# Per-engine instruction orders from a list scheduler, in a causal attention with a second "geometric" softmax and a ternary top-k layer

**Profiler page.** How to read it: one execution, slowest core, us unless ns; L and a number is a source line. 1 busy time by engine, 2 the same in 40 slices (tenths; PEclk the granted TensorE clock), 3 DMA queues, 4 the chain that set the end, 5 groups by cost and what they waited for, 6 DMA issues and landing times.

```text
span 965.7 us, 12678 instructions
## 1 busy us (share of the span) xinstructions
PE 810.1 (84%) x4916; PEld 417.4 (43%) x4916; DVE 578.8 (60%) x1139; ACT 417.8 (43%) x657; POOL 152.6 (16%) x162
## 2 busy tenths in 40 slices
PE   1677995779999997999999976889899999899643
PEld 0364554534444442543444423345445445344333
DVE  5467376675567776456587844536656654655652
ACT  0102440004543424462143352378787678676430
POOL 4000022000002002000020000200232423222443
PEclk9756797557999897998699897899899899799965
DMA  5000000000000000000000002000000000000000
GB/s 153 0 1 6 2 1 1 0 1 6 1 1 1 1 1 8 1 1 1 1 1 1 1 8 75 14 1 1 7 12 7 6 7 12 6 6 6 6 7 17
DMA packets 12436, 9.40 MB, mean 10 GB/s; under 512 B 5778, under 2 KB 11794, under 8 KB 12371
## 3 DMA queue, kind: packets, MB, share of 16 engines
q1 hardware_dynamic: 12242, 8.49, 3.0%
q0 software_dynamic: 128, 0.07, 0.1%
HBM read 5.80 MB, written 2.10 MB: 8 GB/s over the span
## 4 chain that ended last, share of the span: by engine, by line
PE 55%; DVE 13%; ACT 9%; issue 5%; DMA 1%; SPq 1%; POOL 0%; DVEq 0%; POOLq 0%; ACTq 0%
PE acc L1027 20%; PE side L925 10%; ACT probs L552 5%; PE scores L1006 5%; DVE piece_max L745 4%; PE scores L1009 3%; PE scores L1013 2%; PE side L984 2%; PE side L962 2%; PE side L976 2%; PE side L977 1%; PE side L963 1%; PE side L904 1%; DVE h_split L868 1%; PE side L909 1%
## 5 line engine op out<-in xcount | busy, mean ns | idle before, releaser
L552 ACT ACTIVATE probs<-scores 128x1024 f32<-128x1024 f32 (+3 forms) x320 | 275.9, 897 | 403.9 <-PE scores L1013 205.5
L745 DVE TENSOR_REDUCE piece_max<-side 128x1 f32<-128x512 f32 (+3 forms) x320 | 184.4, 607 | 79.5 <-PE side L925 47.4
L1027 PE MATMUL acc<-probs,v_nat 128*32 128x512 f32 (+3 forms) x1280 | 163.7, 585 | 12.0 <-DVE o_raw L770 8.0
L925 PE MATMUL side<-k_stack,q_stack 96*128 96x512 f32 (+3 forms) x320 | 148.0, 513 | 18.6 <-DVE piece_max L745 13.4
L1027 PE MATMUL acc<-probs,ones 128*32 128x512 f32 (+3 forms) x1280 | 159.6, 572 | 0.0
L1006 PE MATMUL scores<-q_stack,k_stack 98*128 98x512 f32 (+3 forms) x320 | 103.3, 423 | 17.3 <-DMA q_stack<-maxima 13.9
L925 PEld LDWEIGHTS side<-k_stack,q_stack 96*128 96x128 f32 x320 | 69.3, 226 | 104.9 <-DVE piece_max L745 77.4
L1006 PEld LDWEIGHTS scores<-q_stack,k_stack 98*128 98x128 f32 x320 | 56.8, 205 | 62.9 <-issue 30.8
L1009 PE MATMUL scores<-q_geo,k_geo 5*128 5x512 f32 (+3 forms) x320 | 66.1, 493 | 7.5 <-ACT probs L552 5.2
L1027 PEld LDWEIGHTS acc<-probs,ones 128*32 128x32 f32 x1280 | 36.6, 115 | 65.8 <-issue 63.4
L868 DVE TENSOR_TENSOR h_split<-side,h_split 128x512 fp32r<-128x512 f32 x32 | 20.9, 687 | 62.2 <-ACT h_split L588 61.8
(11 more groups left out here) (166 smaller groups left out, 1068.3 us busy)
## 6 DMA issues: line engine op xcount, KB each, us to landing
res<-in_L_attn_x_dram SPq DMA_DIRECT2D x4, 512.0 KB, 7.0
out_dram<-res SPq DMA_DIRECT2D x16, 128.0 KB, 1.7
z_work<-in_L_ffn_W_syn_dram SPq DMA_DIRECT2D x1, 1024.0 KB, 5.2
z_work<-in_L_ffn_W_out_dram SPq DMA_DIRECT2D x1, 1024.0 KB, 4.8
k_geo<-geo_split SPq DMA_DIRECT2D x24, 8.0 KB
q_geo<-geo_split SPq DMA_DIRECT2D x24, 8.0 KB
w_qkv<-in_L_attn_Wq_dram SPq DMA_DIRECT2D x1, 256.0 KB, 4.4
tables<-in_cos_table_dram SPq DMA_DIRECT2D x1, 256.0 KB, 4.6
```

Source lines behind the costliest of these rows:

```text
L552: nc.scalar.activation(probs[:, slot % 2, pair, :, off:], scores[:, pair, :, off:], ACT.Exp, scale=ATT_SCALE if kind == 0 else 1.0).then_i ...
L745: free(nc.vector.tensor_reduce(piece_max[:, h, p:p + 1], pt[:, 0:ncol], AX.X, ALU.max), a)
L925: last = nc.tensor.matmul(pt[:, 0:ncol], q_stack[0:STK, b, h, col:col + P], k_stack[0:STK, h // HG, CHUNK * p:CHUNK * p + ncol], start=Tru ...
L1027: last = nc.tensor.matmul(acc[D * h:D * h + D, 0 if k == "values" else 1, off:], lhs, probs[:, slot % 2, h // 2, h % 2, off:], start=first ...
```

**Old kernel.**

| | before |
|---|---|
| median of 3 runs | 963.46 us (953.23 to 963.8) |
| the profiled execution | 967.53 us, span 965.7 us |
| TensorE matmuls busy | 810.1 us (84%), 4916 |
| TensorE weight loads busy | 417.4 us (43%) |
| VectorE busy | 578.8 us (60%) |
| ScalarE busy | 417.8 us (43%) |
| GpSimd busy | 152.6 us (16%) |
| mean granted TensorE clock | 0.853 |

**Task.**

```python
def _L0_attn_ref(x, Wq, Wk, Wv, Wo, head_scales):      # 8 heads, 2 key/value heads, DH = 32
    q, k, v = ...                                       # x @ Wq, x @ Wk, x @ Wv, by heads
    q = _apply_rope(q, cos, sin); k = _apply_rope(k, cos, sin)
    scores = jnp.einsum('bhtd,bhsd->bhts', q, k) * scale
    scores = jnp.where(causal, scores, NEG)
    out = jax.nn.softmax(scores, axis=-1) @ v
    qp = jnp.einsum('bhtd,hd->bht', q[..., :3], dirs)
    kp = jnp.einsum('bhsd,hd->bhs', k[..., :3], dirs)
    geo = jnp.where(causal, qp[..., :, None] * kp[..., None, :], NEG)
    geo_out = jax.nn.softmax(geo, axis=-1) @ v
    out = out + scales * (geo_out - out)
    return out.transpose(0, 2, 1, 3).reshape(Bn, Tn, Cn) @ Wo

def _L0_ffn_ref(x, W_syn, b_syn, W_out, b_out, gamma, beta):   # N = 1024
    z = x_flat @ ternary_quant(W_syn).T + b_syn
    k = max(1, int(N * 0.1))
    thresh = jax.lax.top_k(z, k)[0][:, -1:]
    hidden = jnp.where(z >= thresh, jax.nn.relu(z), 0.0)
    out = hidden @ ternary_quant(W_out).T + b_out
    return layernorm(x + out, gamma, beta)
```

**Modification.** The planner is new. Each piece of work has an engine, a duration, what it depends on and a rank; every flow of an engine is a queue, and the planner takes, over all engines, the piece that can start first (ties within 120 ns by rank). Each engine then has a list of its own. A side unit takes whichever of the two banks is free first. Other parts:

- `z_buf`, `work`, `junk`, `xnT` and `rot` are buffers of their own; the ternary weights are fetched at the start, and the ternary layer's units no longer stand behind the last chunk's preparation and maxima.
- The score mask matmuls are gone: on diagonal blocks GpSimd zeroes the triangle of the exponentials (`cut`), between the exponential and the value matmuls. In the maxima, a VectorE instruction adds the mask while it reduces the diagonal piece.
- The geometric scores contract over 10 rows instead of 5 (the other group's rows are zero in `q_geo`), with `k_geo` half the size.
- `xn`, the copies of `xnT`, half of `q_nat`, `k_stack`, the high parts, the transposed weights and the sums of absolute weights go from VectorE to ScalarE; `geo_prod`, `geo_nat` and two products of the geometric maxima to GpSimd.
- Values and sums of a block are one piece of the plan.

```diff
+    def add(flow, eng, rank, key, ns, after=(), mode=None, empties=None):
+        op[key] = (eng, ns, tuple(after), mode, empties)
+        ranks[key] = rank
+        queue.setdefault((eng, flow), []).append(key)
...
+                for p in range(c + 1):
+                    cols = CHUNK if p < c else (t % TPC + 1) * P
+                    unit("S", 2 * c + 1, ("S", t, h, p), 25 + 0.41 * cols, [("q_in", t, h // HG), ("k_in", t)])
+                    add("S", "dve", 1, ("red", t, h, p), 152 + 1.045 * cols + (20 if p == c else 0), [("unit", "S", t, h, p)],
+                        empties=("S", t, h, p))
...
+    for t in range(NT):
+        unit("z", 6.5, ("xsT", t), 220, [("xn", t)])
...
+            unit("z", 6.5, ("z", t, half), 1180, [("xs_lo", t)] + ([("w_put", 0, 3), ("b_split",)] if t == 0 else []))
+            add("z", "act", 1, ("z", t, half), 800, [("unit", "z", t, half)]
+                + ([("hide", t - 3)] if t >= 3 else [("w_put", 1, 3), ("b_split",)]), empties=("z", t, half))
+        for i in range(3):
+            add("sign", "act", 3, ("sign", t, i), 1900, [("z", t, 0), ("z", t, 1)] if i == 0 else [("sign", t, i - 1)])
+        add("pick", "dve", 5, ("pick", t, 0), 1750, [("sign", t, 2)] + [("unit", "hT", t - 1, 1)] * (t > 0))
...
+            add("score", "pe", 12, ("score", c, g, kind, j, pair), (475 if kind == 0 else 225) * share + 15, first + old,
+                "full" if kind == 0 else "rows")
+            add("exp", "act", 0, ("exp", c, g, kind, j, pair), 170 + 855 * share, [("score", c, g, kind, j, pair)]
+                + ([("vs",) + slots[n - 2]] if n >= 2 else []))
+            if j >= TPC * c:
+                add("cut", "pool", 0, ("cut", c, g, kind, j, pair), 440, [("exp", c, g, kind, j, pair)])
+        e = epilogues.index((c, g, kind))
+        add("vs", "pe", 13, ("vs", c, g, kind, j), 60 + 1700 * share,
+            [("cut" if j >= TPC * c else "exp", c, g, kind, j, PAIRS - 1)]
...
+        first = min(b[0] for b in best)
+        close = [b for b in best if b[0] <= first + SLACK and b[3] == min(best)[3]]
+        start, rank, key, eng, flow, ns, m = min(close, key=lambda b: (b[1], b[0]))
...
-        z_work = sb("z_work", [P, 2, N])
-        z, work = z_work[:, 0], z_work[:, 1]
-        z_buf = [z, tables[:].rearrange("p a t d -> p (a t d)"), head_rows[:].rearrange("p a n -> p (a n)")]
+        z_buf = sb("z_buf", [P, 3, N])
+        w_raw = z_buf[:, 0:2].rearrange("p a n -> p (a n)")
+        work = sb("work", [P, N])
...
+                if k == "cut":
+
+                    c, g, kind, j, pair = a
+                    at = (j - TPC * c) * P
+                    tri = probs[:, slot_no[(c, g, kind, j)] % 2, pair, :, at:at + P]
+                    pool.wait_ge(probs_ready, score_no[a] + 1)
+                    nc.gpsimd.affine_select(out=tri, in_=tri, compare_op=ALU.is_ge, fill=0.0, base=0,
+                                            pattern=[[0, 2], [1, P]], channel_multiplier=-1).then_inc(cut_ready, 1)
...
+                    if p < t // TPC:
+                        free(nc.vector.tensor_reduce(piece_max[:, h, p:p + 1], pt, AX.X, ALU.max), ("S",) + a)
+                    else:
+                        ncol = (t % TPC + 1) * P
+                        free(nc.vector.tensor_tensor_reduce(pt[:, 0:ncol], pt[:, 0:ncol], tail_mask[:, CHUNK - ncol:], 1.0, -3.0e38,
+                                                            ALU.add, ALU.max, piece_max[:, h, p:p + 1]), ("S",) + a)
...
-                        last = nc.tensor.matmul(pt[:, 0:ncol], q_stack[0:STK, b, h, col:col + P],
-                                                k_stack[0:STK, h // HG, CHUNK * p:CHUNK * p + ncol], start=True, stop=full)
-                        if not full:
-                            last = nc.tensor.matmul(pt[:, col:col + P], ident_r[:], mask_r[:, 1], start=False, stop=True)
...
-                    if diagonal:
-                        for i in range(2):
-                            last = nc.tensor.matmul(scores[:, pair, i, off:off + P], ident_r[:], mask_r[:, 0], start=False, stop=True)
```

More of the change, by code:

```diff
@@ L88, in build_plan, with unit @@
[L88 to L93, removed]
+    op, queue, ranks = {}, {}, {}
+    def add(flow, eng, rank, key, ns, after=(), mode=None, empties=None):
+        op[key] = (eng, ns, tuple(after), mode, empties)
+        ranks[key] = rank
+        queue.setdefault((eng, flow), []).append(key)
+    def unit(flow, rank, name, ns, after=()):
+        add(flow, "pe", rank, ("unit",) + name, ns, after, "full")
@@ L129, in build_plan @@
[L129 to L152, removed]
-                continue
[L154 to L167, removed]
-                continue
[L169 to L208, removed]
@@ new lines, in build_plan @@
+        for t in tiles:
+            for h in range(H):
+                for p in range(c + 1):
[3 more added lines that the diff above has]
+                        empties=("S", t, h, p))
+            add("S", "dve", 1, ("mx", t), 180, [("unit", "mT", c - 1)] * (c > 0 and t == tiles[0]))
@@ new lines, in build_plan @@
+        add("geo", "pool", 3, ("geo_max", c), 2650, [("scan", c)])
+        add("geo", "dve", 3, ("geo_top", c), 1830, [("geo_max", c)] + [("geo_dma", c - 1)] * (c > 0))
+        add("geo", "sp", 1, ("geo_dma", c), 8000, [("geo_top", c), ("geo_lo", c), ("geo_hi", c), ("fill",)]
+            + ([("vs", c - 2, G - 1, 1, TPC * (c - 1) - 1)] if c >= 2 else []))
+    add("fill", "pool", 2, ("fill",), 7100)
+    for m in range(2):
+        if m:
+            add("w", "sp", 0, ("w_next",), 500, [("w_cut", 0)])
+        add("w", "act", 1, ("w_abs", m), 2000, [("w_next",) if m else ("w_in", 0)])
+        unit("w", 0, ("wsum", m), 60, [("w_abs", m)])
+        add("w", "dve", 3, ("w_cut", m), 4400, [("unit", "wsum", m)] + [("w_put", 0, 3)] * m, empties=("wsum", m))
+        for i in range(4):
+            unit("w", 0, ("wT", m, i), 440, [("w_cut", m)])
+            add("w", "act", 1, ("w_put", m, i), 600, [("unit", "wT", m, i)], empties=("wT", m, i))
+        if m == 0:
+            add("w", "dve", 2, ("b_split",), 1900, [("late",)])
@@ new lines, in build_plan @@
+    slots = [(c, g, kind, j) for c in range(NCH) for g in range(G) for kind in range(2) for j in range(TPC * (c + 1))]
+    epilogues = [(c, g, kind) for c in range(NCH) for g in range(G) for kind in range(2)]
+    for n, (c, g, kind, j) in enumerate(slots):
+        share = 1 - max(0, j - TPC * c) / TPC
+        for pair in range(PAIRS):
+            first = [("m_dma", c)] if kind == 0 else [("geo_dma", c)]
+            old = [("exp",) + slots[n - 1] + (pair,)] if n else []
+            add("score", "pe", 12, ("score", c, g, kind, j, pair), (475 if kind == 0 else 225) * share + 15, first + old,
[7 more added lines that the diff above has]
+            [("cut" if j >= TPC * c else "exp", c, g, kind, j, PAIRS - 1)]
+            + ([("o_raw",) + epilogues[e - 1], ("d_raw",) + epilogues[e - 1]] if j == 0 and e else []), "columns")
@@ new lines, in build_plan @@
+    for e, (c, g, kind) in enumerate(epilogues):
+        last = [("vs", c, g, kind, TPC * (c + 1) - 1)] + [("mix",) + epilogues[e - 1]] * (e > 0)
+        add("epi", "act", 0, ("d_raw", c, g, kind), 600, last)
+        add("epi", "dve", -1, ("o_raw", c, g, kind), 690, last)
+        add("recip", "dve", 2, ("recip", c, g, kind), 3400, [("d_raw", c, g, kind), ("o_raw", c, g, kind)])
+        add("mix", "pool", 2, ("mix", c, g, kind), 1350 if kind == 0 else 5700,
+            [("recip", c, g, kind), ("late",)] + ([("unit", "o", TPC * c - 1)] if kind == 0 and c else []))
@@ new lines, in build_plan @@
+    for t in range(NT):
+        unit("o", 0, ("o", t), 860, [("mix", t // TPC, G - 1, 1)])
+        add("o", "dve", 0, ("o_add", t), 430, [("unit", "o", t)], empties=("o", t))
+        add("dma", "sp", 0, ("store", t), 500, [("o_add", t), ("y_out", t)])
+    done = {("x", c): 6000 + 1500 * c for c in range(NCH)}
+    done.update({("w",): 9000, ("late",): 14000, ("w_in", 0): 12000, ("w_in", 1): 13000})
+    emptied_by = {}
+    for key, o in op.items():
+        if o[4]:
+            emptied_by.setdefault(o[4], []).append(key)
@@ new lines, in build_plan @@
+    gates = {}
+    for name, keys in emptied_by.items():
+        own, seen = ("unit",) + name, list(keys)
+        for r in seen:
+            seen += [d for d in op[r][2] if d in op and own in op[d][2] and d not in seen]
+        gates[own] = tuple(d for r in seen for d in op[r][2] if d != own and d not in seen)
+    bank = {}
+    holds = [None] * BANKS
+    clock = {e: 0.0 for e in ("pe", "dve", "act", "pool", "sp")}
+    mode = "full"
+    heads = {q: 0 for q in queue}
+    plan = {e: [] for e in clock}
@@ new lines, in build_plan @@
+    landing = {"m_dma": 2300, "geo_dma": 2300, "w_next": 5000}
+    left = len(op)
+    while left:
+        best = []
+        for (eng, flow), keys in queue.items():
+            at = heads[(eng, flow)]
+            if at == len(keys):
```

(162 more changed lines are left out.)

826 lines of the change are left out of this document (425 added, 401 removed).

**Forecast.** The prediction took TensorE to bound the kernel and summed 35 us from score masks, 12 from masks of the maxima and 45 from holes to 92, so 963.5 - 92 = 871 us, with 825 to 925 as the range.

**Outcome.** Run time went down by 7.4%.

| | before | after |
|---|---|---|
| median | 963.63 us (953.23 to 966.24, 4 runs) | 890.88 us (890.13 to 892.08, 4 runs) |
| span of the profiled execution | 965.7 us | 889.3 us |
| TensorE matmuls busy / idle in the span | 810.1 / 155.6 us | 766.3 / 123.0 us |
| VectorE, ScalarE, GpSimd busy | 578.8, 417.8, 152.6 us | 518.6, 453.0, 243.3 us |
| mean granted TensorE clock | 0.853 | 0.829 |

The ratio is 0.926 (95% interval 0.9201 to 0.932): the kernel is 72.7 us faster. Of the 76.4 us that the profiled spans differ by, 43.8 are busy time of TensorE and 32.6 are idle time.

What follows compares the result with a forecast made beforehand.

Steps and rivals of the forecast that it cites:

- TensorE bounds the kernel: Whole kernel: TensorE, busy 810 of 965.7 us, sets the time; VectorE, the next, reaches 579.
- Score masks, 35 us net: Triangle masks of the scores, 53.7 us busy on TensorE, replaced by GpSimd's cuts: 35 us net gained.
- Masks of the maxima, 12 us of 36.7, since VectorE sets the pace: Mask matmuls of the row maxima: removal gains 12 of 36.7 busy us, as VectorE's 607 ns reductions set the pace.
- Holes, 45 us in all: TensorE's idle time: 8 us closed at the front, 10 in the middle, 20 at the tail, 7 from handoffs elsewhere.
- The tail: Last 66 us, TensorE idle 36 us: early weights and ternary matmuls free of the maxima shorten it by 20 us.
- The first 50 us: Start of the kernel, TensorE idle 31 us: 8 us gained; loads and a first chain stay.
- The 10 us in the middle: TensorE's 12 idle us at 550 to 600 us, where ternary weights are fetched and cut: 10 us gained.
- The sum: Whole kernel: 35 + 12 + 45 = 92 us gained, so 963.5 - 92 = 871 us.
- The way to the other side: cuts queue on GpSimd: 64 diagonal blocks each lose 2 us and holes move to the middle: about 1000 us; slower by over 2%, 0.06.

**Why the prediction was right, and where its terms missed.**

The kernel went from 963.6 to 890.9 us, 72.7 us less. The largest cause that was shown is work taken off TensorE: with the mask matmuls of the scores alone put back (and GpSimd's cuts taken out), every order kept, the kernel took 922.1 us (+31.2), and with those of the row maxima alone put back 897.2 us (+6.3). That is 37.5 of the 72.7 us, if the two add, which was not tried. The other half is order, and it is shown less well. Three runs step through it from before to after ("side units" are TensorE's pieces of work that go through the two side banks: preparation, row maxima, ternary layer):

| kernel | us | step |
|---|---|---|
| before | 963.6 | |
| all of the change, but side units in the old sequence | 909.1 | -54.5 |
| free sequence, ternary matmuls and weight preparation behind the last maxima | 897.6 | -11.4 |
| weight preparation early, ternary matmuls behind the last maxima | 882.5 | -15.1 |
| after: ternary matmuls early too | 890.9 | +8.4 |

If the masks are worth 37.5 us in the first step as well, 17 us of it are left for the engines' own lists, the free choice of a bank, the new buffers, the geometric scores over 10 rows and the moved copies. That remainder was not taken apart. One of its suspects was tried: with three kinds of copies put back on VectorE the kernel took 876.0 us, 14.9 less than after, so moving them off VectorE did not bring the gain. In that run and in the last three steps all orders were planned anew, and each moved the time by 8 to 15 us. So a single such step may be in part an accident of the new plan; the two mask numbers are free of this.

Point by point:

- **TensorE bounds the kernel.** This held: it is busy 86% of the span after, and with the copies back on VectorE the kernel was faster although VectorE was busy 541.3 us instead of 518.6.
- **Score masks, 35 us net.** This held, with 31.2 measured in the new order. The prediction took 23 us from the chain of waits (its row says 2% of the span, which is 19; the longer view of the chain says 2.4%, which is 23) and 53.7 from the group's busy time, and chose between them. What the profiles show is nearer: with the masks put back TensorE is busy 37.6 us more and idle 8.3 us less. In the order of the kernel before, the same swap gained nothing (last point).
- **Masks of the maxima, 12 us of 36.7, since VectorE sets the pace.** The direction was right, most of them were hidden, but the size was 6.3 us and the reason was half of it. The row that the prediction reads for this says that VectorE's reductions stood idle 79.5 us before they ran, 47.4 of it waiting for TensorE's maxima. Where the maxima run alone, the two engines take turns over two banks: four pieces take 3.16 us without the mask matmuls and 3.15 us with them.
- **Holes, 45 us in all.** By subtraction 35.2 us remain for this term (72.7 - 37.5), and that remainder holds everything else in the change; in the profiles TensorE's idle time fell by 32.6 us. The tail was right in size: idle TensorE in the last 66 us fell from 36 to 15.6 us, 20 as forecast. The first 50 us gave 6 us of 8, but from 50 to 200 us TensorE is idle 33.2 us instead of 30.9. The 10 us in the middle failed: the prediction said that early weights and ternary matmuls free of the maxima "can fill the middle and shorten the tail". The ternary matmuls shorten the tail, but they run ahead of the last chunk's maxima, beside the third chunk's attention, and then hardly anything is left to run beside the maxima. From 550 to 650 us TensorE issued 159 matmuls at a granted clock of 0.57 and was idle 21.7 us; in the 100 us before the last maxima of the kernel before, 450 to 550, it issued 523 at 0.86 and was idle 1.0 us. With the ternary matmuls held behind the maxima the kernel took 882.5 us, 8.4 less. The early weights do not fill the middle either. With their preparation held back as well the kernel took 897.6 us, but TensorE was idle 11.4 us from 500 to 650 us, hardly more than the 10.3 with early weights; the loss stood in the last 150 us, 63.9 us idle instead of 50.0.
- **The sum.** All three terms were too high, the score masks by 4 us, the masks of the maxima by 6 and the holes by 10, and together they are the miss of 20 us (871 against 890.9). That the holes came as near as 35 of 45 is in part luck, since one part of the change that was to fill them cost 8.4 us.
- **The way to the other side: cuts queue on GpSimd.** It did not happen in the new order, and its mechanism is real. The same cuts put alone into the kernel before made it 984.8 us, 20 us slower, with TensorE waiting 34.6 us for them behind GpSimd's epilogue products. In the kernel after, whose planner has the cuts and GpSimd's other work on its clock, the wait is 2.9 us. So the masks' 31 us need the removal *and* an order in which the cuts come in time. The Trainium skill, "TensorE: Matmul & The Clock Gate", section "Step-by-step: what each phase is for", states that TensorE is the only engine that reorders, and only its weight loads. GpSimd's cuts after its products at 129.7 us in that run, although TensorE had been idle for them since 123.5 us, agree with that.

**What to carry to other kernels.**

What a removed instruction gives is neither its group's busy time nor its share of the chain: for the score masks these were 53.7 and 23 us, and 31 came. With the masks put back the busy time of the whole engine grew by 37.6 us, which is closer. Where two engines take turns over two banks, extra work of 39.1 us on one of them cost 6.3 us. A piece of work that moves to an idle engine brings a handoff. The order must leave that engine time for it, or the same move costs time (20 us here, instead of the gain of 31).

Independent work can be spent only once. In this kernel the ternary layer could stand beside the last maxima, or stay for the tail. Spent before the maxima, it left them nearly alone on the chip from 550 to 650 us; held until after them, it left a tail with 38.8 us of idle TensorE. The two were within 8.4 us of each other.

When a planner orders the engines, a small edit gives a whole new order. Here one that put more work on VectorE made the kernel 14.9 us faster. A step of that size is evidence for its cause only if the orders are kept.

**What the runs showed of the hardware that was not expected.**

- VectorE's reduce with the mask added, on 128x512 from PSUM, took 699 ns on average beside 687 ns for the plain reduction. The second instruction, which reads the accumulator, is listed with 141 ns (x128, 18.1 us), but it overlaps the first: at 604.29 us the masked reduction of 384 columns lasts 0.56 us and the read, from 604.76 us on, ends 0.05 us after it.
- Matmuls of the maxima of 512 columns took 736 ns on average from 550 to 650 us, with the clock at 0.57, and 551 ns over the kernel before. So the stage in which TensorE waited for reductions also had a slower TensorE, and part of the loss stands in the profile as busy time: the maxima rose from 148.0 to 178.6 us for the same 320 matmuls.
- Groups of matmuls overlap. In the kernel before their busy times add up to 1004 us, and the engine is busy 810.1 us.
